# Releasing a batch of gathers by the gram matrices instead of the measures in a recommendation tower

**Profiler page.** The page is one execution under the profiler, slowest core; times in us unless marked ns, Lnnn a source line. Parts: engine busy times, 40 slices in busy tenths (PEclk is TensorE's granted clock), DMA queues, the critical chain, the costliest instruction groups (busy, mean ns, idle before and its releaser), DMA issues.

```text
span 978.6 us, 17226 instructions
## 1 busy us (share of the span) xinstructions
PE 684.7 (70%) x6955; PEld 523.5 (53%) x6955; DVE 510.8 (52%) x705; ACT 299.1 (31%) x730; POOL 413.3 (42%) x422
## 2 busy tenths in 40 slices
PE   2545665757776775867777685776777687688887
PEld 2433443435654564655555564565565466556666
DVE  2775755565455635535554554655445564547630
ACT  1212222323332333322423322242333233234442
POOL 5774444555335345434434434444443534540000
PEclk9996676879777777868768777876877777788899
DMA  6110100111010011000101001010100100100000
GB/s 166 29 28 18 20 16 15 22 19 22 14 21 18 13 20 19 19 16 17 21 14 22 17 18 18 16 20 16 22 15 20 20 13 14 18 16 4 1 2 1
DMA packets 22607, 20.20 MB, mean 21 GB/s; under 512 B 12016, under 2 KB 14720, under 8 KB 22528
## 3 DMA queue, kind: packets, MB, share of 16 engines
q0 software_dynamic: 13312, 13.66, 7.7%
q1 hardware_dynamic: 8400, 4.33, 1.7%
q10 hardware_dynamic: 816, 1.11, 0.4%
HBM read 19.07 MB, written 0.01 MB: 19 GB/s over the span
## 4 chain that ended last, share of the span: by engine, by line
PE 62%; issue 26%; DVE 6%; another core or an unknown queue 3%; ACT 2%; ACTq 0%; DVEq 0%
PE b_z L354 12%; PE b_mix L330 9%; PE b_l L418 8%; PE b_a L321 7%; PE b_y L342 7%; PE b_l L396 7%; PE b_a L312 4%; PE b_l L425 3%; PE b_l L404 1%; PE b_l L434 1%; PE b_l L384 1%; PE b_x L372 1%; DVE nrm L777 1%; PE b_x L364 1%
## 5 line engine op out<-in xcount | busy, mean ns | idle before, releaser
L255 POOL DMA_INDIRECT emb<-in_tbl,idx x416 | 412.6, 992 | 467.8 <-PE b_a L321 333.8
L354 PE MATMUL b_z<-V 128*32 128x34 f32 x4096 | 133.1, 214 | 212.1 <-issue 206.1
L354 PEld LDWEIGHTS b_z<-V 128*32 128x32 f32 x4096 | 90.3, 119 | 257.4 <-issue 246.0
L803 DVE RECIPROCAL rstd_y<-std_y 128x32 f32<-128x32 f32 x64 | 22.4, 350 | 274.6 <-ACT std_y L515 274.5
L791 DVE TENSOR_TENSOR yb<-b_y,bias_y 128x1024 f32<-128x1024 f32 x64 | 78.3, 1224 | 96.3 <-PE b_y L342 91.5
L510 ACT ACTIVATE sq<-yb 128x1024 f32<-128x1024 f32 x64 | 67.7, 1058 | 170.6 <-DVE yb L791 159.0
L330 PE MATMUL b_mix<-mix,byn 128*128 128x128 f32 x512 | 114.3, 398 | 1.1 <-issue 1.0
L494 ACT ACTIVATE embt<-b_a 128x512 f32<-128x512 f32 (+1 forms) x64 | 33.0, 516 | 261.5 <-PE b_a L312 237.7
L321 PE MATMUL b_a<-gram_w,embt 128*128 128x128 f32 x416 | 94.7, 397 | 25.4 <-ACT embt L494 19.4
L330 PEld LDWEIGHTS b_mix<-mix,byn 128*128 128x128 f32 x512 | 108.3, 310 | 1.8 <-issue 1.4
L321 PEld LDWEIGHTS b_a<-gram_w,embt 128*128 128x128 f32 x416 | 90.1, 314 | 28.9 <-ACT embt L494 20.2
(11 more groups left out here) (131 smaller groups left out, 709.5 us busy)
## 6 DMA issues: line engine op xcount, KB each, us to landing
emb<-in_tbl,idx POOLq DMA_INDIRECT x416
dense<-in_r_dense_t SPq DMA_DIRECT2D x16, 128.0 KB
V<-in_L_rec_Wl ACTq DMA_DIRECT2D x1, 1056.0 KB
w<-in_W_top SPq DMA_DIRECT2D x2, 512.0 KB
w<-in_W_top SPq DMA_DIRECT2D x1, 768.0 KB
out_y<-y_sb SPq DMA_DIRECT2D x16, 0.5 KB
idx<-in_ids SPq DMA_DIRECT2D x1, 195.0 KB
wd<-in_L_rec_Wd SPq DMA_DIRECT2D x1, 128.0 KB
```

Of the source, the lines that this page charges most:

```text
L255: pool.indirect_dma_start(out=emb[t % 2][:, f, :], out_offset=None, in_=tables[f], in_offset=bass.IndirectOffsetOnAxis(ap=idx[:, t, f:f + ...
L354: last = nc.tensor.matmul(b_z[32 * q:32 * q + 32, GRAM * j:GRAM * (j + 1)], v[:, 0:NP], v, start=True, stop=True)
```

**Old kernel.**

- median of 3 runs: 982.1 us (981.19 to 985.98)
- profiled execution, its own time: 980.39 us
- span of its profile: 978.6 us
- TensorE matmul busy: 684.7 us (70%)
- VectorE busy: 510.8 us (52%)
- GpSimd busy: 413.3 us (42%)
- ScalarE busy: 299.1 us (31%)
- mean granted TensorE clock: 0.798 of full speed

**Computes.**

```python
e = jnp.stack([tbl_0[ids[:, 0]], ..., tbl_25[ids[:, 25]]], axis=1)
x = layer_norm(dense_t @ Wd.T, gd, bd)
y = layer_norm(jnp.einsum('bnd,ed->bne', sparse_t, Ws), gs, bs)
y = layer_norm(jnp.einsum('bne,pn->bep', y, Wsi), gsi, bsi)
T = jnp.concatenate([x[:, None, :], jnp.swapaxes(y, 1, 2)], axis=1)
Z = jnp.einsum('bnd,bmd->bnm', T, T)
out = layer_norm(Z[:, TRIL_I, TRIL_J] @ Wl.T, gl, bl) * mask
h = jnp.concatenate([out, r_dense_t], axis=1)
h = jnp.maximum(h @ W_top1 + b_top1, 0.0)
h = jnp.maximum(h @ W_top2 + b_top2, 0.0)
y = h @ W_top3
```

**Modification.** The condition on which GpSimd begins a batch is another one. `gram_done` counts the gram matrices done, one per quarter, at the end of the quarter; `gw_done` counts the measures, done in the middle of a quarter. With `PROJECT = 6` the new condition is met at the end of the quarter before the one in whose middle the old one was. The counts go by `after`, which waits for nothing if the value is zero or less: before, the first two batches waited for no measures, now the first nine wait for no gram matrices. The wait on `nrm_ready`, which guards the buffers, stays.

```diff
                 for b in range(4):
                     after(pool, nrm_ready, 2 * (t - 2) + b // 2 + 1)
 
-                    after(pool, gw_done, 4 * t + b - 1)
+                    after(pool, gram_done, 4 * t + b - PROJECT - 2)
                     for f in features(b):
                         pool.indirect_dma_start(out=emb[t % 2][:, f, :], out_offset=None, in_=tables[f],
                                                 in_offset=bass.IndirectOffsetOnAxis(ap=idx[:, t, f:f + 1], axis=0)
```

**Forecast.** TensorE was taken to set the pace, losing most time to gram-matrix pauses (206.1 us) while gathers are in flight. 41 batches gaining 3.9 us and 14 gaining 2.8 make 199 us; with a little kept back, 790 us, range 740 to 870.

**After the run.** Run time went down by 17.8%.

The changed kernel takes 806.22 us (median of 10 runs, 799.89 to 808.99) against 980.75 us (10 runs, 974.11 to 986.02): a ratio of 0.8218, 95% interval 0.8189 to 0.8248. That is 174.5 us less. The span of its profile is 809.7 us.

What follows compares the result with a forecast made beforehand.

Steps and rivals of the forecast that it cites:

- the opening: Start of the run: the first nine batches are no longer held by TensorE at all; no gain counted for them.
- The shift of the start: Each quarter: a batch starts at about 406.6 instead of 410.47, 3.9 us earlier; the quarter goes from 13.8 to about 9.9.
- Two sizes: Batches of eight gathers gain the same 3.9 us; the one quarter in four with the interaction gains 2.8 us.
- some 7 us kept back in all: Whole run: a little held back from the 199 us for what the earlier gathers may hold up instead.
- The prediction's 199 us: Gain over 55 batches after the first nine: 41 gain 3.9 us and 14 gain 2.8 us.
- The counter-case: Pauses only move into transposes, mixing and measures; 0.2 us more per quarter, about 995 us; chance of slower 0.06.

**Why the prediction was right but for the opening.**

The main cause: the gathers moved from under the gram matrices to under the first part of the quarter (one round of TensorE's loop, which ends with the gram matrices). While gathers are being issued, the engines seem to be handed new instructions slowly; the runs below speak for this reading. The gram matrices are 64 short matmuls in a row and pause after the first 30 or so; the transposes, the mixing, the measures and the layers are fewer and longer, and hardly lose. The pauses of the gram matmuls fall from 206.1 to 103.6 us, and TensorE runs at a higher granted clock (0.916 of full speed in the mean, against 0.798). Of 980.75 us, 174.5 go.

- **Place, not lead.** With gathers begun at the new place but a quarter later, later than in the kernel before, the time was 827.5 us, where the kernel before took 955.9 us on the same chip. Begun a quarter earlier but at the old place, it was 962.7 us.
- **Instructions, not data.** With the old condition for the gathers and the gram matrices done by a quarter as many matmuls of four times the width (a kernel that leaves out the products of three samples in four), the time was 810.8 us against 955.9, and TensorE's idle time before them, of matmuls and weight loads together, fell from 452.2 to 6.0 us. That run alone can't tell few matmuls from few weight loads; but in the opening of the changed kernel small copies of ScalarE and VectorE, which load no weights, pause as well. What it is that keeps instructions from coming was not tried.
- **The shift of the start was sized right, and that a quarter shrank by as much has luck in it.** The prediction moved the start of a batch by 3.9 us, let it end as the gram matrices begin, and took 3.9 us off a quarter of 13.8. The start moved by 3.9 us, and a usual quarter of the changed kernel (403.27 to 412.89 us) is 9.6 us long, where 9.9 was foreseen. But the batch was to end 8.4 us after the quarter's beginning and ended after 10.3, as its gathers themselves took longer; the gram matrices lay under it to their end and kept half of their pauses. In that quarter they gave 3.2 us of the 4.2, and the work ahead of them, at a higher clock, the rest. Over a whole tile they gave about 11 us of 15 and the other work about 4.
- **Two sizes were off and cancelled.** The prediction gave a batch of eight gathers the full 3.9 us, and only 2.8 to the quarter with the interaction (the wide layer over the pair products, 4.56 us of TensorE). The quarter with the eight gathers went from 16.4 to 13.6 us, by 2.8: its gathers still run into the gram matrices. The one with the interaction went from 13.9 to 9.9, by 4.0: its gathers are nearly over when the gram matrices begin. A whole tile went from 58.0 to 43.2 us, by 14.8, where the sum of the prediction's terms was 14.5.
- **The step that failed: the opening.** The prediction noted that the first nine batches are no longer held by TensorE, and gave this no price, apart from some 7 us kept back in all. Unheld, eight batches run on end while the weights are prepared, and the first gram matrices come at 121.9 us instead of 85.3. With only the opening freed and the old condition kept after it, the kernel was 22 us slower (1004.6 against 982.5 us). The prediction's 199 us less these 22 make 177, and 174.5 were measured. That would account for the distance from the forecast 790 to 806, though in the changed kernel the price is known only to lie between 13 and 30 us.
- **The counter-case did not come.** The pauses were feared to move whole into the transposes, the mixing and the measures, for 995 us. In the regular quarters these run as fast as before or faster: eight mixing matmuls take 1.06 us in a usual quarter, and 1.91 us in a quarter of the same kind before. In the opening some of it did come: TensorE's measures of the second batch start 36.5 us later.
- **A gain that was not in the sum by name.** On the chain that ended last, some 80 us came out of pauses and some 97 us out of TensorE's own work, which has the same 6,955 matmuls. Of the 97, some 36 are the gram matmuls, which are broken up less, and some 60 the mixing and the measures, the work right behind them; the layers and the interaction gave next to nothing. That is the clock: eight mixing matmuls take 1.06 us at a granted clock of 1.00, the higher level of 2.4 GHz, and took 1.91 us after a stretch full of pauses, at 0.50, the lower one.

**What to carry to other kernels.**

When an engine pauses between short instructions and nothing in the profile releases it, look at what GpSimd's gathers do at that moment, and lay them over stretches of few, long instructions; when the rows are needed matters less. Read the start and the end of a batch against the engine's own stages, quarter by quarter, and price separately what the gathers still cover after the move and what the clock gives back: here the sum came out close partly because these two balanced. Any wait that is loosened by a count is loosened most at the start of the program, where the count is not yet positive: price the opening by itself.

**What was not expected of the hardware.**

While indirect gathers are issued on end, small instructions of ScalarE and VectorE are held up as well, not only TensorE's. In the opening ScalarE ran 19 copies in 2.25 us, and then about one in 1.40 us until the copies were done; VectorE ran 20 in 1.76 us and then paused before each of the other 18, 19.8 us in all. TensorE in the gram matrices went on with 1 to 6 matmuls in 0.7 or 1.4 us after a first run of some 30. It looks as if each engine had a stock that is spent at full speed, and were then served slowly until the gathers are over; no run tried this, and the size of the stock is not the same everywhere. In the kernel before, ScalarE's 40 copies began in a gap of the gathers (none was issued from 20.2 to 24.7 us) and ran in 4.83 us, the last of them under gathers; all 38 of VectorE ran under gathers without a pause, in 3.69 us (timeline of VectorE, before and after):

```profile
25.78 3.69 DVE L696 COPY wsq<-V 128x4 f32<-128x4 f32 x38
```

```profile
37.85 1.76 DVE L696 COPY wsq<-V 128x4 f32<-128x4 f32 x20
```

The Trainium skill, page "Runtime: NRT & Kernel Launch", section "Instruction fetch mechanics", states that instructions come in blocks of 16 KiB over a DMA queue of the sequencer's own, and that the cost of crossing a block is mostly hidden. The size agrees with the trace for one instruction queue, which moved 0.90 MB in 55 packets, 16 KB each; another moved 0.20 MB in 24 packets of 8 KB. These are 79 packets, and the gram matmuls alone paused 300 times: pauses every few instructions are not what such blocks would give by themselves, and no run here shows whether it is the fetch or something else that the gathers hold up.
